# Ranking four chunks at once in the second adjacency pass of a two-layer graph kernel

## The edit

The second pass takes the four chunks together, block by block. A PSUM bank holds one half block (the even or the odd rows) of two chunks, in its lower and its upper 64 partitions. At the first half of a block the bank gets the rest product of the last block and the rank product of this one; at the second half it gets one product with `step_w`, which steps from the even to the odd rows. Stages and spill layout follow, and a byte load is issued as four DMAs. The columns' order in DRAM follows too. The fifth chunk has no early units, four more units are late, and the norms of the ranked chunks move behind the ranking, into the chunks that follow.

```diff
+step_w = sb("step_w", [P, D], BF16)
+fill(step_w[:, :], 0.0)
+select(step_w, ALU.not_equal, -BIG, 0, ((1, D),))
+select(step_w, ALU.not_equal, BIG - 1.0, D, ((1, D),))
...
-            def ranks_of(pair, k):
-                c, at = k % 2, PAIR_SLOTS * pair + k
...
-                for lo, hi in COLUMNS:
-                    if k < 2:
-                        nc.tensor.matmul(bank(c)[lo:hi, :], minus_ident[:, lo:hi], shift[:, :].to_broadcast([P, CHUNK]),
-                                         start=True, stop=False, skip_group_check=True)
-                    else:
-                        tile, i = PAIR_TILES * pair + (k - 2) // UNIT, (k - 2) % UNIT
-                        nc.tensor.matmul(bank(c)[lo:hi, :], rest_w[:, lo:hi],
-                                         slot((tile + 3) % RING)[:, i * CHUNK:(i + 1) * CHUNK],
-                                         start=False, stop=False, skip_group_check=True)
-                tile, i = PAIR_TILES * pair + k // UNIT, k % UNIT
-                for lo, hi in COLUMNS:
-                    last = nc.tensor.matmul(bank(c)[lo:hi, :], rank_w[:, lo:hi],
-                                            slot((tile + 3) % RING)[:, i * CHUNK:(i + 1) * CHUNK],
-                                            start=False, stop=True, skip_group_check=True)
...
+            def rank_step(block, half, q):
+                step, k = FULL * block + 2 * half + q, FULL * block + 2 * q
+                if step >= 2:
+                    pe.wait_ge(ranks_out, step - 1)
+                if half == 0:
+                    pe.wait_ge(masks_made, (k + 1) // UNIT + 1)
+                    for upper, (lo, hi) in enumerate(COLUMNS):
+                        if block == 0:
+                            nc.tensor.matmul(bank(q)[lo:hi, :], minus_ident[:, 0:D], shift[:, :].to_broadcast([P, CHUNK]),
+                                             start=True, stop=False, skip_group_check=True)
+                        else:
+                            nc.tensor.matmul(bank(q)[lo:hi, :], rest_w[:, D:2 * D], masks_of(k + upper - FULL),
+                                             start=False, stop=False, skip_group_check=True)
+                for upper, (lo, hi) in enumerate(COLUMNS):
+                    last = nc.tensor.matmul(bank(q)[lo:hi, :], step_w[:, :] if half else rank_w[:, 0:D],
+                                            masks_of(k + upper), start=False, stop=True, skip_group_check=True)
+                last.then_inc(ranks_made, 1)
...
+            def quad_b():
...
+                for block in range(BLOCKS):
+                    for i, (half, q) in enumerate(((0, 0), (0, 1), (1, 0), (1, 1))):
+                        rank_step(block, half, q)
+                        if block:
+                            ranked_f32(FULL * block + i)
...
-EARLY = (tuple(zip((1, 2, 4, 5, 7), ((jc, 5) for jc in range(RESIDENT)))),
+EARLY = ((),
+         tuple(zip((2, 3, 4, 6, 7), ((jc, 5) for jc in range(RESIDENT)))),
...
-LATE = ((0, 3), (1, 3), (2, 3), (3, 3), (4, 3), (5, 5), (5, 6), (5, 7), (0, 4), (1, 4), (2, 4), (3, 4), (4, 4), (5, 4))
+LATE = ((1, 2), (2, 2), (3, 2), (4, 2), (0, 3), (1, 3), (2, 3), (3, 3), (4, 3), (5, 5), (5, 6), (5, 7),
+        (0, 4), (1, 4), (2, 4), (3, 4), (4, 4), (5, 4))
...
-                sp.dma_start(adj[:, s, :].rearrange("p (g c) -> p g c", g=4), source.rearrange("g p c -> p g c"))\
-                    .then_inc(bytes_in[s], 16)
+                for k in range(4):
...
+                    sp.dma_start(adj[:, s, k * (WIDE // 4):(k + 1) * (WIDE // 4)], source).then_inc(bytes_in[s], 16)
...
-                    if s > FULL and g in (2, 4, 6):
+                    if s > FULL + 2 and g in (2, 4, 6):
                         norm_part(s - 1, chunk_at(s - 1), g // 2 - 1)
-                    if s == FULL and 1 <= g <= 6:
-                        done = FULL - 2 + (g - 1) // 3
+                    if s <= FULL + 2 and 1 <= g <= 6:
+                        done = 2 * (s - FULL) + (g - 1) // 3
                         norm_part(done, chunk_at(done), (g - 1) % 3)
```

More of the change, by code:

```diff
@@ L70 @@
 HALF = CHUNK // 2
-RANKS = UNIT
-PAIR_TILES = 2 * UNITS
-PAIR_SLOTS = 2 * BLOCKS
 GROUP = 2 * UNIT
@@ L85, with mask_free @@
 FULL = CHUNKS - RANKED
+RANK_TILES = FULL * UNITS
+RANK_STEPS = RANK_TILES * UNIT
+def mask_free(tile):
+    block, chunk = divmod(UNIT * tile + UNIT - 1, FULL)
+    return min(FULL * (block + 1) + chunk // 2 + 1, RANK_STEPS)
 LEFT, RIGHT, BOTH = (0, HALF), (HALF, CHUNK), (0, CHUNK)
@@ L95 @@
 THIRDS += ((2, UNIT - 1, 0, LEFT), (2, UNIT - 1, 1, RIGHT))
-EARLY = (tuple(zip((1, 2, 4, 5, 7), ((jc, 5) for jc in range(RESIDENT)))),
+EARLY = ((),
+         tuple(zip((2, 3, 4, 6, 7), ((jc, 5) for jc in range(RESIDENT)))),
          tuple(zip((0, 1, 3, 4, 6, 7), [(jc, 6) for jc in range(RESIDENT)] + [(0, 7)])),
[L100 to L103, removed]
-LATE = ((0, 3), (1, 3), (2, 3), (3, 3), (4, 3), (5, 5), (5, 6), (5, 7), (0, 4), (1, 4), (2, 4), (3, 4), (4, 4), (5, 4))
+         tuple(zip((0, 2, 3, 5, 6), [(jc, 7) for jc in range(1, RESIDENT)] + [(0, 0)])),
+         tuple(zip((0, 2, 3, 5, 6), [(jc, 0) for jc in range(1, RESIDENT)] + [(0, 1)])),
+         tuple(zip((0, 2, 3, 5, 6), [(jc, 1) for jc in range(1, RESIDENT)] + [(0, 2)])))
+LATE = ((1, 2), (2, 2), (3, 2), (4, 2), (0, 3), (1, 3), (2, 3), (3, 3), (4, 3), (5, 5), (5, 6), (5, 7),
+        (0, 4), (1, 4), (2, 4), (3, 4), (4, 4), (5, 4))
 EARLY_AT = [(FULL + k, g) for k, chunk in enumerate(EARLY) for g, _ in chunk]
@@ L168 @@
 MIDDLE = 3
+H_TURNED = {(FULL, 0): (0, 1), (FULL, 7): (2, 3), (FULL + 1, 7): (4,)}
+H_TURNED |= {(s, 0): (s - 1,) for s in range(FULL + 2, CHUNKS)}
 def steps_ahead(o):
@@ L219, in adjacency_layers @@
         reps = e_now[:, 0:3, :]
-        more_stage = hi_mid[:, 0:PAIRS, :].rearrange("p b d -> p (b d)").bitcast(U8)
+        x_bytes = hi_mid[:, :, :].rearrange("p b d -> p (b d)").bitcast(U8)
+        stage_bytes = stage[:, :, :].rearrange("p h x -> p (h x)")
         low_bytes = low[:, :, :].rearrange("p b d -> p (b d)").bitcast(U8)
-        row_stages = [stage[:, 0, :], stage[:, 1, :], low_bytes[:, 0:WIDE], low_bytes[:, WIDE:2 * WIDE]]
-        stages = [stage[:, :, :], more_stage.rearrange("p (c x) -> p c x", c=2)]
+        row_stages = [low_bytes[:, 0:WIDE], low_bytes[:, WIDE:2 * WIDE], stage[:, 0, :], stage[:, 1, :]]
+        stages = [place.rearrange("p (h x) -> p h x", h=2)
+                  for place in (x_bytes[:, 2 * WIDE:4 * WIDE], low_bytes, stage_bytes, x_bytes[:, 0:2 * WIDE])]
         e_all = hi_mid[:, :, :].bitcast(F32)
@@ L254, in turn_bank @@
         def turn_bank(i, n, last=False):
-            return 6 + n % 2 if last else 5 + (TURNS * i + n) % 3
+            return 6 - n % 2 if last else 5 + (TURNS * i + n) % 3
         gamma, beta, bias = (reps[:, i, :].unsqueeze(1).to_broadcast([P, PER_CHUNK, D]) for i in range(3))
@@ L359, in bytes_wait @@
             if n is not None and n not in [load_of(v) for v in range(u % 2, u, 2)]:
-                eng.wait_ge(bytes_in[n % RING], 16 * (n // RING + 1))
+                eng.wait_ge(bytes_in[n % RING], 4 * 16 * (n // RING + 1))
         def weights_of(place, b, c0, c1, resident):
@@ L423, in _ @@
             for spill in spilled:
-                sp.wait_ge(spill, 16 * FULL * UNITS // (2 * len(stages)))
+                sp.wait_ge(spill, 16 * UNITS // 2)
             for spill in row_spilled:
@@ L434, in _ @@
                     sp.wait_ge(w_by_act, converted // 2)
-                if n // 2 < RANKED - RESIDENT:
-                    source = row_spill[:, 1 - n % 2, :, :]
-                else:
-                    chunk = n // 2 - (RANKED - RESIDENT)
-                    source = w_spill[chunk // 2, g:g + 4, :, chunk % 2, :]
-                sp.dma_start(adj[:, s, :].rearrange("p (g c) -> p g c", g=4), source.rearrange("g p c -> p g c"))\
-                    .then_inc(bytes_in[s], 16)
+                for k in range(4):
+                    if n // 2 < RANKED - RESIDENT:
+                        source = row_spill[k, 1 - n % 2, :, :]
+                    else:
+                        quad, chunk = divmod(n // 2 - (RANKED - RESIDENT), 2)
+                        source = w_spill[quad, g + k, chunk * D:(chunk + 1) * D, :, :].rearrange("p h c -> h p c")
+                    sp.dma_start(adj[:, s, k * (WIDE // 4):(k + 1) * (WIDE // 4)], source).then_inc(bytes_in[s], 16)
             parts = ((0, LAST * PER_CHUNK, LAST), (LAST * PER_CHUNK, BLOCKS - 2, LAST + 1), (BLOCKS - 2, BLOCKS, OUTPUTS))
@@ L495, in _ @@
                 nc.gpsimd.tensor_copy(e_now[:, r, :], e_all[:, row_of(0, r), :]).then_inc(e_staged, 1)
+            fill(step_w[:, :], 0.0)
+            pool.wait_ge(consts_made, CONSTS + 1)
+            select(step_w, ALU.not_equal, -BIG, 0, ((1, D),))
+            pool.wait_ge(consts_made, CONSTS + 2)
+            select(step_w, ALU.not_equal, BIG - 1.0, D, ((1, D),))
             pool.wait_ge(e_step, E_STEPS0 + 2 * E_GROUPS)
@@ L568, in turn_rows @@
```

(120 more changed lines are left out.)

## What the kernel has to compute

```python
def _L0(e, adj, ...):            # e: 5120 x 64 from two dense products
    h = adj @ (adj.T @ e)
    return layernorm(h) + res
def _L1(input, adj, weight, bias):
    support = input @ weight
    mask = adj != 0
    rank = cumsum(mask, axis=1)
    deg = rank[:, -1:]
    k = minimum(deg, 100.0)
    pos = rank - (deg - k)
    w = mask * where(pos > 0, 0.5 ** (k - pos), 0.0)
    return w @ support + bias
x = layernorm(x + _L0(x, adj, ...))
x = layernorm(x + _L1(x, adj, weight, bias))
```

## The kernel as it stood

| | us |
|---|---|
| median of 3 runs | 672.43 |
| the three runs | 677.35, 672.43, 672.39 |
| profiled execution: time | 672.69 |
| profiled execution: span | 670.8 |
| PE busy | 657.3 (98%) |
| VectorE busy | 463.7 (69%) |
| ScalarE busy | 368.7 (55%) |
| DMA moved | 239.53 MB, mean 357 GB/s |

### Its profile

The page is one execution under the profiler, slowest core; times in us unless marked ns, Lnnn a source line. Parts: engine busy times, 40 slices in busy tenths (PEclk is TensorE's granted clock), DMA queues, the critical chain, the costliest instruction groups (busy, mean ns, idle before and its releaser), DMA issues.

```text
span 670.8 us, 17812 instructions
## 1 busy us (share of the span) xinstructions
PE 657.3 (98%) x7541; PEld 381.9 (57%) x7541; DVE 463.7 (69%) x500; ACT 368.7 (55%) x517; POOL 24.4 (4%) x59
## 2 busy tenths in 40 slices
PE   8999999999999999999999999999999999899996
PEld 5665555555555455555555555666566666455566
DVE  6989999999999998523336562863624615668885
ACT  2465656566665565866667667231411412587773
POOL 2001000000001000000000000000000000000000
PEclk9999999999999999999999999999999999999999
DMA  8999999999999999799999999999999997835502
GB/s 362 425 420 418 422 414 423 403 406 413 403 422 401 421 397 424 307 345 375 384 380 355 374 375 384 417 397 381 404 421 408 409 406 319 299 104 203 181 2 79
DMA packets 32834, 239.53 MB, mean 357 GB/s; under 512 B 3344, under 2 KB 3728, under 8 KB 12176
## 3 DMA queue, kind: packets, MB, share of 16 engines
q1 hardware_dynamic: 29328, 225.67, 84.3%
q10 hardware_dynamic: 3456, 13.11, 4.8%
HBM read 224.35 MB, written 14.42 MB: 356 GB/s over the span
## 4 chain that ended last, share of the span: by engine, by line
PE 86%; DMA 4%; DVE 4%; ACT 3%; issue 2%; SPq 0%; ACTq 0%; DVEq 0%
PE psum L718 25%; PE psum L545 21%; PE psum L672 16%; PE psum L579 7%; PE psum L738 5%; PE psum L743 5%; DMA adj<-adj_rows 4%; PE psum L576 4%; PE psum L686 2%; DVE halves L1020 1%; DVE halves L1032 1%; ACT halves L897 1%; ACT low L845 1%; ACT w_bytes L845 1%; PE psum L639 1%
## 5 line engine op out<-in xcount | busy, mean ns | idle before, releaser
L718 PE MATMUL psum<-adj,t 128*64 128x256 f32 x1600 | 205.2, 379 | 0.6 <-ACT t L874 0.6
L845 ACT ACTIVATE w_bytes<-psum,odd 128x512 f32 (+1 forms) x200 | 129.5, 685 | 90.1 <-PE psum L579 88.4
L545 PE MATMUL psum<-adj,e_now 128*64 128x512 f32 x640 | 171.6, 594 | 0.7 <-DMA adj<-adj_rows 0.5
L718 PEld LDWEIGHTS psum<-adj,t 128*64 128x64 f32 x1600 | 111.5, 137 | 62.6 <-ACT t L874 0.8
L1032 DVE TENSOR_TENSOR_SCAN halves<-halves 128x1280 bf16<-128x1280 bf16 x48 | 137.0, 2854 | 1.7
L1149 DVE TENSOR_SCALAR halves<-adj 128x2560 bf16<-128x2560 f32 x32 | 47.6, 1493 | 73.0 <-DMA adj<-adj_cols 62.8
L672 PE MATMUL psum<-halves,hi_mid 128*64 128x512 bf16 x720 | 90.0, 380 | 1.9 <-ACT halves L897 1.9
L576 PEld LDWEIGHTS psum<-minus_ident,halves 128*64 128x64 bf16 x960 | 58.0, 110 | 21.8 <-issue 17.8
L579 PEld LDWEIGHTS psum<-big_ident,halves 128*64 128x64 bf16 x960 | 56.3, 110 | 23.0 <-issue 21.7
L579 PE MATMUL psum<-big_ident,halves 128*64 128x128 bf16 x960 | 65.7, 219 | 0.0
L576 PE MATMUL psum<-minus_ident,halves 128*64 128x128 bf16 x960 | 65.5, 219 | 0.1
(11 more groups left out here) (104 smaller groups left out, 604.3 us busy)
## 6 DMA issues: line engine op xcount, KB each, us to landing
adj<-adj_cols SPq DMA_DIRECT2D x80, 1280.0 KB, 8.2
adj<-adj_rows SPq DMA_DIRECT2D x64, 1280.0 KB, 9.9
t<-adj_rows SPq DMA_DIRECT2D x16, 1280.0 KB, 9.9
adj<-w_spill SPq DMA_DIRECT2D x8, 1280.0 KB, 6.1
w_spill<-hi_mid ACTq DMA_DIRECT2D x8, 640.0 KB, 9.0
w_spill<-stage ACTq DMA_DIRECT2D x8, 640.0 KB, 9.1
adj<-row_spill SPq DMA_DIRECT2D x2, 1280.0 KB, 7.2
row_spill<-stage ACTq DMA_DIRECT2D x4, 320.0 KB, 8.6
```

Of the source, the lines that this page charges most:

```text
L545: last = nc.tensor.matmul(bank(c // 2)[low_row:low_row + D, :], e_now[:, r, :], a_slot(j % A_RING)[:, k * CHUNK:(k + 1) * CHUNK], start=fi ...
L718: last = nc.tensor.matmul(h_of(s)[upper * D:(upper + 1) * D, :], t[:, block, :], adj[:, tile % RING, at + c0:at + c1], start=block == 0, s ...
L845: nc.scalar.activation(to, bank(turn_bank(i, n, last_tile)), ACT.Relu, bias=odd[:, int(SINGLE[half]):int(SINGLE[half]) + 1])\
```

## Timing with the edit

Change in run time: +20.2%.

| | us |
|---|---|
| before, median of 4 runs | 673.92 (672.39 to 677.35) |
| changed, median of 4 runs | 810.04 (809.15 to 811.03) |
| ratio, 95% interval | 1.2018 (1.1975 to 1.2061) |
| profiled execution of the changed kernel: span | 808.1 |

A forecast was written before the change was run, and what follows sets the result against it. The prediction took TensorE to bind from about 277 to 572 us, with loads limiting part of the gain. It summed 672.4 - 17.3 (fewer products) + 11 (waiting for loads) - 2 (tail) = 664 us, range 657 to 672.

The forecast's parts named there:

- a longer queue of units: In the tail behind the pass, more queued units may win 2 us.
- 17.3 us by the sum: In the second pass's ranking, six pairs per block instead of eight remove 80 pairs of 0.216 us, all on the path.
- 11 of the 17.3 us to be lost to the loads: From ranking through fifth chunk, loads can't follow TensorE's saving, so some 11 us go to waiting.
- the fifth chunk done near 427 us: End of the fifth chunk with loads binding; TensorE alone would be done by 416 us.
- the DMA rate as the limit: From ranking through fifth chunk, 57.7 MB move at an estimated 400 GB/s, taking 144 us.
- The rival named: If 376 GB/s is the ceiling, ranking stays 138 us, four units add 6.5 us: 680 us; no separate chance given.

## Afterwards

### Why the prediction was wrong

The prediction was 664 us, from 657 to 672, with 0.6 for faster by over 1%; the changed kernel took 810.04 us, 1.2018 times the time before.

**The main cause was in the diff, and the prediction gave it no term.** For the last stage its sum held one term, 2 us to be won by a longer queue of units; the new way of loading the bytes was put at nothing. These byte loads went from one DMA with 128 partitions outermost to four whose source is 2 x 64 x 640 with the half outermost. Such a load moves at 52 GB/s with a DMA share of 0.13, what two of sixteen engines would show. Eight loads of 1.31 MB then take 10.5 MB / 52 GB/s = 202 us, and the profile has them from 578 to 788 us; from 590 us on TensorE is busy for 86 of 198 us. With these loads alone issued for 64 partitions each, so that 64 stands outermost, the kernel took 680.85 us: 129 us less. And the kernel before, with nothing changed but its byte loads, issued as four DMAs each with an outermost dimension of 4, took 706.79 us at 104 GB/s and a share of 0.26.

The Trainium skill, DMA: Bandwidth & Descriptors, section "Why a DMA increments its semaphore by 16 and not by 1", states that the number of engines of a DMA is the largest up to 16 that divides the outermost dimension (above 1) of both of its access patterns. The traces agree: 2 and 4 outermost gave shares of 0.13 and 0.26, where 2/16 and 4/16 are 0.125 and 0.25.

**The clock fell in that stage too, and cost the path little.** The granted clock in 590 to 788 us is 0.72 of full speed on average, a mean of the 2.4 GHz and the 1.2 GHz level; after a wait of 15.25 us for converted bytes ten products took 2.35 us that took 1.25 us before it. But 92% of the chain from 585 us on lies on the loads, which were issued one behind the other from 580 to 766 us. Behind the last wait, of 19.3 us, the first 30 products took 3.1 us and the next 30 took 1.7, so about 1.4 us of the 136 is the clock's, an estimate. With the loads repaired the last stage has a clock of 0.99.

**The saving on TensorE was near what was forecast, and the path gave none of it back.** Eight pairs of products became six per block, 17.3 us by the sum. Busy time in 281 to 416 us fell from 134.64 to 121.09 us, by 13.6 us, but the pass ended at 574 us instead of 572. The prediction expected 11 of the 17.3 us to be lost to the loads, with the fifth chunk done near 427 us; 13.9 us were idle in the ranking and 5.6 in the fifth chunk, which no longer has units of the last stage between its tiles, and that chunk was done near 441.5 us.

**The reason given for that loss was wrong in the ranking.** The prediction took the DMA rate as the limit, 400 GB/s by its estimate, because the DMA engines showed a share of 0.99 at 376 GB/s. With the f32 products moved one block ahead of the rank products (and the loads repaired), the same tiles and spills moved at 424 GB/s, the ranking took 118 us and the kernel 665.24 us, 0.9859 times the time before. What had limited it was the round of a slot in the ring of four: 10.27 us to landing, 1.50 us for the mask, 5.4 us until TensorE has used the tile. With the small gaps between them that makes 17.46 us for four tiles, 4.37 us a tile, as slow as TensorE had been before (4.32 us). The landing in it is no constant: it was 8.3 us with most of the spills left out, where the ranking took 121 us. Both explanations allow that run, and it decides nothing by itself.

In the fifth chunk the loads did bind: TensorE was busy for about 20 of 25.5 us, at 401 GB/s in the changed kernel and at 425 with the f32 products ahead. In that last kernel the chunk was done near 425 us, close to the 427 us of the prediction, and the time came close to its 664 us; but there the ranking lost next to nothing and the fifth chunk some 6 us, so the sum is not confirmed by it.

**The rival named was right in its time and wrong in its mechanism.** It said 680 us (its terms, 672.4 + 6.5, make 679), if the ranking did not get shorter and four more units came behind the pass. With the byte loads repaired 680.85 us was measured; the pass ended at 572 us as before, and four units of 1.62 us, 6.5 us, are about what the time lies above the 674.66 us of before. But 376 GB/s was no ceiling. That the pass ended where it had, with a ranking that was somewhat shorter and a fifth chunk that waited for its tiles, is in part luck.

**The tail was to win 2 us by its longer queue.** It didn't. With the loads repaired, TensorE was busy for 96.11 of 103 us from 574 us on, against 91.98 of 99 us behind the pass before: idle time the same, 6.9 and 7.0 us.

### What to carry to other kernels

Read each changed access pattern in a diff for its outermost dimension before its bytes: a layout that "follows", in a stage that had slack (a DMA share of 0.42 before), cost 129 us, against the 17.3 us that the change was about. When TensorE's share of a ring's round shrinks, add up the round (landing, preparation, use until release) and divide by the slots; a DMA share near 1 does not say that the rate is at its ceiling (380 GB/s at 0.98 became 424). Work that needs no preparation can go first to hand the slot back early.

### What the runs showed of the hardware

- In the ranking a DMA share of 0.98 stood beside 380 GB/s and one of 1.01 beside 424, and in the fifth chunk 1.00 stood beside 401. A share near 1 did not show that the rate was at its limit.
- An issue on SyncE's queue lasted 6.22 us (median) for a load of 320 KB with an outermost 2, and 0.43 us for one of the same size with 128. The slow load held the issuing queue for about the time of its transfer: 327,680 B at 52 GB/s are 6.3 us.
